# Gate and up matmuls in plain f32 with the router's columns beside them, and the softmax shifts of the attention loop redistributed by heads

## The chip, the cores and the metric

The kernel runs on the 8 cores of one Trainium2 chip. Each core computes one of the 8 batch elements and exchanges nothing with the others. The metric is the device time of the slowest core in microseconds (us). The profile shows one execution on its slowest core, core 7. "PE" is TensorE, "DVE" VectorE, "ACT" ScalarE, "POOL" GpSimd.

## The reference

One layer of cross attention and one of mixture of experts, on 256 tokens of width 128 in each batch element, all in float32. Cut to what matters:

```python
def attn(q, k, v, mask, ...):              # 16 heads of 8
    qh, kh, vh = split(q @ w_q.T + b_q), split(k @ w_k.T + b_k), split(v @ w_v.T + b_v)
    p = softmax(qh @ kh.T / sqrt(8) + mask)
    return merge(p @ vh) @ w_o.T + b_o

def ffn(x):                                # 16 experts of 64, shared one of 128
    scores = sigmoid(x @ router.T)         # bias, two best of four groups, four best experts
    tw = 2.5 * chosen / sum(chosen)
    g, u = x @ gate_w.T, x @ up_w.T        # every expert for every token
    return sum_e tw_e * ((silu(g_e) * u_e) @ down_e) + (silu(x @ sg) * (x @ su)) @ sd

x = x + attn(layernorm(x), ctx, ctx, ...)
x = x + ffn(layernorm(x))
```

## The kernel before

All five engines run one program each, written out by hand in order; an instruction waits on semaphores and everything behind it on its engine waits too.

**Loading.** SyncE loads `x`, waits for it, and then issues `middle` (mask, w_v, biases, w_o, router, routing bias), `w_gate_up` in two parts and `w_down`. ScalarE's queue loads `front` (ctx, w_k, w_q). `middle` gates the values projection, the first scores (they stand behind that projection on PE) and the first maximum.

**Attention loop.** Tokens lie in two tiles of 128 (t = 0, 1), heads in pairs. A unit u (0 to 15) is one tile and two heads, 128x512 scores; four units are a quad q (0 to 3). For each quad PE computes `scores(q)` (L418). DVE adds the mask and takes the row maximum, head by head (`maxima(u)`, L879: two instructions of 128x256 each with its maximum read out). The maximum is then subtracted by `shift(u)`, which exists on POOL (L300), ACT (L704, one instruction per head, which computes max minus score) and DVE (L893). `SHIFT_ON` says which engine does which unit. PE transposes the shifted unit (`turn(u)`, L434, four transposes), ACT takes the exponential from PSUM (`exps(u)`, L712), and PE multiplies with the values (`weigh(q, n)`, L449, n = 0, 1 for two units each). `turn(u)` also waits until `exps(u - 2)` has freed its PSUM bank. `keep_o` (ACT, last one on DVE), `turn_o` (PE) and `over_sums` (DVE) take the output of a quad, divide by the sum and lay it out by tokens; `turn_back`, `keep_o_t`, `project_o`, `residual` follow for a tile once its two quads are done. Tile 0's second layernorm (`variance2`, `centre2`, L923 on) and `turn_x(0)` come at the end of the loop.

**Weights in two halves.** f32r is a form of f32 that PE takes in one pass at less precision. So ACT rounds the gate and up weights to f32r (`high_weights(p)`, L734, five parts p = 0 to 4) and POOL subtracts the rounded ones from the originals (`low_weights(p)`, L317). Both are spread through the attention loop. The normalised x gets the same treatment: `keep_x2` on ACT and `low_x2` on DVE (L945).

**Feed-forward part.** Stage i (0 to 9) is tile t = i // 5 and part p = i % 5; part 0 is the shared expert (256 columns of gate and up together), the others 512 columns each. `gate_up(i)` (L499) makes three f32r matmuls: high by high, low weights by high x, high weights by low x. The router's logits have two plain f32 matmuls of their own (`route(t)`, L492) into `ps_chain[t]`, 16 columns. Then ACT `silu(i)`, DVE `hidden(i)`, a weighting by expert on DVE or POOL, PE `turn_hidden(i)`, ACT `keep_hidden(i)`, PE `project_down(i)`. `tanh(t)` on ACT starts the routing chain of 13 small DVE steps. A table load of ScalarE (`idle_silu`) stands between the last exponential and `tanh(0)`.

PE's order in the feed-forward part is L620 to L655, ACT's order is L758 to L825, DVE's begins at L1065.

Of the kernel before, what the change touches and what calls it, by code (L numbers as in the profile page):

```python
# [109 lines left out]
GATE_UP_HALVES = slice(0, gate_up_of(SECOND_LOAD).start), slice(gate_up_of(SECOND_LOAD).start, 2 * HIDDEN)  # L110
# [12 lines left out]
MIDDLE, MIDDLE_N = columns(mask=TT * S, w_v=D, b_v=D, b_o=D, w_o=D, router=E, b_e=E)  # L123


def build(nc, x, front, middle, w_gate_up, w_down, out):
# [5 lines left out]
    with es:  # L132
# [18 lines left out]
        wo_t, router_t, b_e = mid_sb[:, MIDDLE["w_o"]], mid_sb[:, MIDDLE["router"]], mid_sb[:, MIDDLE["b_e"]]  # L151
# [29 lines left out]
        x2_high, x2_low = sb("x2_high", [P, TT, P], f32r), sb("x2_low", [P, TT, P], f32r)  # L181
# [10 lines left out]
        gate_up_high, gate_up_low = sb("gate_up_high", [P, 2 * HIDDEN], f32r), sb("gate_up_low", [P, 2 * HIDDEN], f32r)  # L192
# [88 lines left out]
        def _(pool):  # L281
# [36 lines left out]
            def low_weights(p):  # L318

                pool.wait_ge(weights_high, p + 1)  # L320
                cols = gate_up_of(p)
                nc.gpsimd.tensor_tensor(gate_up_low[:, cols], gate_up_t[:, cols], gate_up_high[:, cols].bitcast(f32),  # L322
                                        ALU.subtract).then_inc(weights_low, 1)

# [31 lines left out]
        def _(pe):  # L356
# [135 lines left out]
            def route(t):  # L492

                pe.wait_ge(x2_low_ready, t + 1)
                nc.tensor.matmul(ps_chain[t][:, 0:E], x2_high[:, t, :].bitcast(f32), router_t, start=True, stop=False)
                nc.tensor.matmul(ps_chain[t][:, 0:E], x2_low[:, t, :].bitcast(f32), router_t, start=False, stop=True)\
                    .then_inc(logits_done, 1)

            def gate_up(i):  # L499
                t, p = divmod(i, PARTS)  # L500
                n = 2 * len(chunks_of(p)) * P
# [12 lines left out]
                if p == 0:  # L514
                    pe.wait_ge(x2_high_ready, t + 1)
                cols = gate_up_of(p)
                if i == STAGES - 1:
                    halves = [(gate_of(i), slice(cols.start, cols.start + n // 2)), (up_of(i), slice(cols.start + n // 2, cols.stop))]
                else:
                    halves = [(gate_up_banks[i % 4][:, 0:n], cols)]  # L520
                for out, cols in halves:
                    nc.tensor.matmul(out, x2_high[:, t, :], gate_up_high[:, cols], start=True, stop=False)  # L522
                    nc.tensor.matmul(out, x2_high[:, t, :], gate_up_low[:, cols], start=False, stop=False)  # L523
                    if p == 0:
                        pe.wait_ge(x2_low_ready, t + 1)
                    last = nc.tensor.matmul(out, x2_low[:, t, :], gate_up_high[:, cols], start=False, stop=True)  # L526
                last.then_inc(gate_up_done, 1)
# [106 lines left out]
            route(1)  # L634
# [23 lines left out]
        def _(act):  # L658
# [53 lines left out]
            def exps(u):  # L712
                act.wait_ge(turned, u + 1)
                mine = len(shifted_heads("A", u))

                for at, sign in ((slice(0, mine), -1.0), (slice(mine, 2), 1.0)):
                    if at.start < at.stop:
                        last = nc.scalar.activation(prob[:, u, at].rearrange("p n k s -> p (n k s)"),  # L718
                                                    ps_t[u % 2][:, at.start * S:at.stop * S], ACT.Exp, scale=sign)
                last.then_inc(exps_done, 1)  # L720
# [9 lines left out]
            def keep_x2(t):  # L730
                act.wait_ge(x2_turned, t + 1)
                nc.scalar.copy(x2_high[:, t, :], ps_chain[t][:, 0:P]).then_inc(x2_high_ready, 1)

            def high_weights(p):  # L734
                cols = gate_up_of(p)
                act.wait_ge(gate_up_loaded[p >= SECOND_LOAD], 16)
                nc.scalar.copy(gate_up_high[:, cols], gate_up_t[:, cols]).then_inc(weights_high, 1)  # L737
# [41 lines left out]
            high_weights(1)  # L779
# [3 lines left out]
            high_weights(2)  # L783
# [6 lines left out]
            high_weights(3)  # L790
# [37 lines left out]
        def _(dve):  # L828
# [64 lines left out]
            def shift(u):  # L893
# [3 lines left out]
                nc.vector.tensor_tensor(sco[:, u, at], sco[:, u, at], mx[:, u, at].unsqueeze(2).to_broadcast([P, len(heads), S]),  # L897
# [47 lines left out]
            def low_x2(t):  # L945

                dve.wait_ge(x2_high_ready, t + 1)
                nc.vector.tensor_tensor(x2_low[:, t, :], ps_chain[t][:, 0:P], x2_high[:, t, :].bitcast(f32), ALU.subtract)\
                    .then_inc(x2_low_ready, 1)
# [125 lines left out]
            shift(3)  # L1075
# [6 lines left out]
            shift(7)  # L1082
# [5 lines left out]
            shift(11)  # L1088
# [12 lines left out]
            low_x2(0)  # L1101
# [22 lines left out]
            low_x2(1)  # L1124
# [77 lines left out]
```

## Time and profile before

| | before |
|---|---|
| median of 2 runs | 51.77 us (50.39 to 53.15) |
| the profiled execution | 50.27 us, its slowest core's span 48.1 us |
| spans of the cores | 46.5 to 48.1 us |
| PE busy | 40.6 us (85%), 383 matmul instructions |
| PE weight loads busy | 31.1 us (65%) |
| DVE busy | 34.0 us (71%), 169 instructions |
| ACT busy | 30.8 us (64%), 75 instructions |
| POOL busy | 23.9 us (50%), 36 instructions |
| HBM read | 2.70 MB |

The span runs from the first to the last instruction of one core; the 50.27 us of the same execution has 2.2 us around it. The shares are averages over three stages: until about 11 us the core loads and projects, until about 30 us it is in the attention loop, and after that in the feed-forward part. Matmuls are pipelined, so what one costs its successors is read from the distance between two starts, and its duration in the profile is longer than that.

### The profile page before, as it was taken

The page shows a single profiled execution, that of the slowest core. Times are in us where ns is not written, and L with a number is a line of the kernel's source. Part 1 is how long each engine was busy: PE and PEld are TensorE (multiplying, and loading weights), DVE is VectorE, ACT ScalarE, POOL GpSimd, SP SyncE. Part 2 cuts the span into 40 slices and gives each one's busy share as a digit, 9 for nine tenths or more (in the row PEclk, how much of TensorE's full clock was granted, in tenths as well). Part 3 has the DMA queues.
Part 4 walks back from the last instruction along what each step waited for, and adds up shares of the span by engine and source line. Part 5 has one row for each costly group of instructions (what it writes and reads, how often), then busy time and mean ns, then how long its engine had stood idle before and what let it go on. Part 6 is the DMA issues. An engine that isn't in the chain of part 4 may idle for free.

```text
span 48.1 us, 1157 instructions; the slowest of 8 cores (46.5 to 48.1 us)
## 1 busy us (share of the span) xinstructions
PE 40.6 (85%) x383; PEld 31.1 (65%) x383; DVE 34.0 (71%) x169; ACT 30.8 (64%) x75; POOL 23.9 (50%) x36
## 2 busy tenths in 40 slices
PE   2999699197799899979989799999969999979900
PEld 1334267176788577748847587878849789959700
DVE  1009625309999999999999996389996998985020
ACT  0896358006589999997996899943659376084100
POOL 3992400052992979888987998600148000470000
PEclk9999999999999999999999999999999999999999
DMA  0650789999730000000000000000000000001001
GB/s 0 106 207 15 102 271 273 257 253 328 293 142 4 20 0 0 0 0 0 0 14 0 0 0 0 0 7 0 0 0 0 0 0 14 0 0 49 6 0 55
DMA packets 1157, 2.90 MB, mean 60 GB/s; under 512 B 128, under 2 KB 512, under 8 KB 1152
## 3 DMA queue, kind: packets, MB, share of 16 engines
q1 hardware_dynamic: 1008, 2.57, 19.3%
q10 hardware_dynamic: 144, 0.26, 1.7%
q8 instruction: 3, 0.05, 0.5%
q14 instruction: 2, 0.02, 0.1%
HBM read 2.70 MB, written 0.13 MB: 59 GB/s over the span
## 4 chain that ended last, share of the span: by engine, by line
PE 37%; DMA 18%; ACT 16%; DVE 12%; POOL 6%; issue 5%; DVEq 0%; ACTq 0%
DMA mid_sb<-middle 12%; PE ps_t L446 8%; ACT prob L718 8%; DMA x_in<-x 6%; POOL sco L304 4%; PE ps_s L561 4%; PE ps_c L561 4%; PE ps_s L430 3%; DVE sco L889 2%; PE ps_o L546 2%; PE ps_s L526 2%; PE ps_t L546 2%; PE ps_s L522 2%; ACT gate_up_high L737 2%; PE ps_s L523 2%
## 5 line engine op out<-in xcount | busy, mean ns | idle before, releaser
L889 DVE CUSTOM_DVE_ANT_0 sco<-ps_s,mid_sb 128x256 f32<-128x256 f32 x32 | 11.4, 418 | 2.0 <-PE ps_s L430 2.0
L304 POOL TENSOR_TENSOR sco<-sco,mx 128x512 f32<-128x512 f32 (+1 forms) x9 | 8.9, 993 | 2.9 <-DVE mx L889 2.8
L446 PE MATMUL ps_t<-ident,sco 128*128 128x128 f32 x64 | 8.9, 277 | 1.2 <-ACT sco L708 0.7
L718 ACT ACTIVATE prob<-ps_t 128x512 f32<-128x512 f32 (+1 forms) x17 | 9.0, 572 | 1.2 <-PE ps_t L446 1.0
L446 PEld LDWEIGHTS ps_t<-ident,sco 128*128 128x128 f32 x64 | 7.0, 141 | 2.4 <-POOL sco L304 1.3
L322 POOL TENSOR_TENSOR gate_up_low<-gate_up_t,gate_up_high 128x512 fp32r<-128x512 f32 (+1 forms) x5 | 7.2, 1442 | 0.9 <-ACT gate_up_high L737 0.9
L361 PE MATMUL ps_s<-zeros 128*128 128x512 bf16 (+1 forms) x12 | 4.6, 535 | 0.9 <-POOL zeros L282 0.9
L461 PE MATMUL ps_o<-prob,v_ext 128*32 128x128 f32 x128 | 4.9, 278 | 0.3 <-ACT prob L718 0.3
L708 ACT ACTIVATE sco<-sco,mx 128x256 f32<-128x256 f32 x7 | 3.3, 511 | 3.0 <-DVE mx L889 3.0
L330 POOL TENSOR_TENSOR hid_w<-hid,e_w 128x256 f32<-128x256 f32 x4 | 2.6, 670 | 5.1 <-DVE hid L1019 5.1
L749 ACT ACTIVATE g_act<-ps_s,rstd 128x256 f32<-128x256 f32 (+1 forms) x8 | 3.5, 453 | 2.1 <-PE ps_s L526 2.1
L461 PEld LDWEIGHTS ps_o<-prob,v_ext 128*32 128x32 f32 x128 | 3.0, 109 | 1.6 <-ACT prob L718 0.9
L897 DVE TENSOR_TENSOR sco<-sco,mx 128x512 f32<-128x512 f32 x4 | 3.9, 971 | 0.1
L522 PE MATMUL ps_s<-gate_up_high,x_high 128*128 128x512 f32 (+1 forms) x9 | 3.6, 397 | 0.0
L361 PEld LDWEIGHTS ps_s<-zeros 128*128 128x128 bf16 x12 | 1.5, 135 | 3.1 <-issue 2.2
L526 PE MATMUL ps_s<-gate_up_high,x_low 128*128 128x512 f32 (+1 forms) x9 | 3.2, 356 | 0.0
L310 POOL TENSOR_TENSOR rstd<-var,neg_half 128x1 f32<-128x1 f32 x2 | 1.1, 552 | 4.1 <-DVE var L933 4.1
L523 PE MATMUL ps_s<-gate_up_low,x_high 128*128 128x512 f32 (+1 forms) x9 | 3.1, 340 | 0.0
L737 ACT CAST gate_up_high<-gate_up_t 128x512 fp32r<-128x512 f32 (+1 forms) x5 | 2.9, 578 | 0.0
L315 POOL TENSOR_TENSOR x_bias<-x_in,mid_sb 128x256 f32<-128x256 f32 x1 | 0.7, 727 | 4.2 <-DMA mid_sb<-middle 4.2
L889 DVE DVE_READ_ACCUMULATOR2_ANT mx<- 128x1 f32 x32 | 2.6, 82 | 0.0
L561 PEld LDWEIGHTS ps_c<-down_t,hid_t 128*128 128x128 f32 x18 | 2.4, 191 | 0.2
(163 smaller groups left out, 92.0 us busy)
## 6 DMA issues: line engine op xcount, KB each, us to landing
gate_up_t<-w_gate_up SPq DMA_DIRECT2D x1, 768.0 KB, 9.1
down_t<-w_down SPq DMA_DIRECT2D x1, 576.0 KB, 10.1
mid_sb<-middle SPq DMA_DIRECT2D x1, 528.0 KB, 5.8
gate_up_t<-w_gate_up SPq DMA_DIRECT2D x1, 384.0 KB, 6.4
front_sb<-front ACTq DMA_DIRECT2D x1, 257.0 KB, 3.2
x_in<-x SPq DMA_DIRECT2D x1, 128.0 KB, 2.9
out<-y_sb SPq DMA_DIRECT2D x2, 64.0 KB, 1.6
```

The costliest lines, as they stand in the source:

```text
L304: nc.gpsimd.tensor_tensor(sco[:, u, at], sco[:, u, at], mx[:, u, at].unsqueeze(2).to_broadcast([P, len(heads), S]), ALU.subtract).then_inc ...
L322: nc.gpsimd.tensor_tensor(gate_up_low[:, cols], gate_up_t[:, cols], gate_up_high[:, cols].bitcast(f32), ALU.subtract).then_inc(weights_low, 1)
L361: nc.tensor.matmul(bank[:, 0:cols], zeros[:].to_broadcast([P, P]), zeros[:].to_broadcast([P, cols]), start=True, stop=True)
L446: last = nc.tensor.transpose(ps_t[u % 2][:, at:at + P], sco[:, u, n, k * P:(k + 1) * P], ident[:])
L461: last = nc.tensor.matmul(ps_o[r * ROWS:(r + 1) * ROWS, n * P:(n + 1) * P], v_ext[:, k, g * PER_QUAD + r, :], prob[:, first + r // 2, r % ...
L522: nc.tensor.matmul(out, x2_high[:, t, :], gate_up_high[:, cols], start=True, stop=False)
L523: nc.tensor.matmul(out, x2_high[:, t, :], gate_up_low[:, cols], start=False, stop=False)
L526: last = nc.tensor.matmul(out, x2_low[:, t, :], gate_up_high[:, cols], start=False, stop=True)
L561: last = nc.tensor.matmul(ps_down[t][min(p, 1)], hid_t[:, t, c, :], down_t[:, c, :], start=(c < 2), stop=(c == 0 or c == NC - 1))
L718: last = nc.scalar.activation(prob[:, u, at].rearrange("p n k s -> p (n k s)"), ps_t[u % 2][:, at.start * S:at.stop * S], ACT.Exp, scale=sign)
L889: nc.vector.tensor_tensor_reduce(out=sco[:, u, m, :], in0=ps_s[r][:, n * S:(n + 1) * S], in1=mask_sb[:, t, :], scale=1.0, scalar=LOWEST, o ...
L897: nc.vector.tensor_tensor(sco[:, u, at], sco[:, u, at], mx[:, u, at].unsqueeze(2).to_broadcast([P, len(heads), S]), ALU.subtract).then_inc ...
```

## The change

1. `gate_up(i)` makes one plain f32 matmul where it made three in f32r. `high_weights`, `low_weights`, `low_x2` and their buffers are gone; the matmuls wait for the loads themselves.
2. The 16 columns of the router's weights move from `middle` to `w_gate_up`, behind the shared expert's columns, so that `gate_up` of part 0 has 272 columns and gives the logits too. `route(t)` is gone. `tanh(t)` reads its logits from the gate and up bank and waits for that stage; the stage that takes the bank next waits for `tanh`.
3. `keep_x2(0)` moves from ACT to DVE; `keep_x2(1)` stays on ACT.
4. The shifts: DVE did units 3, 7, 11, 15 whole, ACT 5, 9, 13 whole, POOL 1, 2 and the even ones from 4 whole, and unit 0 was split. Now units 1, 4, 6, 8, 10, 12 are POOL's; units 0, 2, 3, 5, 7, 9, 11, 13, 14 are split, head 0 on ACT and head 1 on POOL; unit 15 is split between ACT and DVE. Every shift computes max minus score, so that `exps` is always a single instruction with scale -1. For this POOL's and DVE's subtraction takes the broadcast maximum as its first operand.
5. In PE's order `turn_o(0)` and `turn_o(1)` stand ahead of `scores(2)` and `scores(3)`, and `gate_up(0)` ahead of `turn_o(3)`.

```diff
-HEADS_ON = {"P": {"P": (0, 1)}, "A": {"A": (0, 1)}, "D": {"D": (0, 1)}, "S": {"A": (0,), "P": (1,)}, "T": {"D": (0,), "P": (1,)},
-            "U": {"A": (0,), "D": (1,)}}
-SHIFT_ON = "SPPDPAPDPAPDPAPD"
+HEADS_ON = {"P": {"P": (0, 1)}, "S": {"A": (0,), "P": (1,)}, "U": {"A": (0,), "D": (1,)}}
+SHIFT_ON = "SPSSPSPSPSPSPSSU"
...
-    return slice(chunks_of(p).start * 2 * P, chunks_of(p).stop * 2 * P)
+    return slice(chunks_of(p).start * 2 * P + (E if p else 0), chunks_of(p).stop * 2 * P + E)
...
+        def logits_of(t):
+
+            return gate_up_banks[t * PARTS % 4][:, 2 * P:2 * P + E]
...
-                nc.gpsimd.tensor_tensor(sco[:, u, at], sco[:, u, at], mx[:, u, at].unsqueeze(2).to_broadcast([P, len(heads), S]),
+                nc.gpsimd.tensor_tensor(sco[:, u, at], mx[:, u, at].unsqueeze(2).to_broadcast([P, len(heads), S]), sco[:, u, at],
                                         ALU.subtract).then_inc(shifted["P"], 1)
...
                 if t == 0:
-                    pe.wait_ge(weights_high, p + 1)
-                    pe.wait_ge(weights_low, p + 1)
+                    pe.wait_ge(gate_up_loaded[p >= SECOND_LOAD], 16)
...
+                if i >= 4 and (i - 4) % PARTS == 0:
+
+                    pe.wait_ge(r_tanh_ready, (i - 4) // PARTS + 1)
                 if p == 0:
-                    pe.wait_ge(x2_high_ready, t + 1)
+                    pe.wait_ge(x2_t_ready, t + 1)
...
-                    nc.tensor.matmul(out, x2_high[:, t, :], gate_up_high[:, cols], start=True, stop=False)
-                    nc.tensor.matmul(out, x2_high[:, t, :], gate_up_low[:, cols], start=False, stop=False)
-                    if p == 0:
-                        pe.wait_ge(x2_low_ready, t + 1)
-                    last = nc.tensor.matmul(out, x2_low[:, t, :], gate_up_high[:, cols], start=False, stop=True)
+                    last = nc.tensor.matmul(out, x2_t[:, t, :], gate_up_t[:, cols], start=True, stop=True)
...
+            turn_o(0)
             scores(2)
-            turn_o(0)
...
-            route(0)
+            gate_up(0)
             turn_o(3)
-            gate_up(0)
...
-                act.wait_ge(logits_done, t + 1)
+                act.wait_ge(gate_up_done, t * PARTS + 1)
```

ACT's new order in the loop (each line of before that is gone or new):

```diff
             exps(0)
+            shift(2)
             keep_queries(2)
             exps(1)
-            high_weights(0)
+            shift(3)
             exps(2)
             exps(3)
             shift(5)
-            high_weights(1)
             keep_o(0)
             exps(4)
             exps(5)
-            high_weights(2)
+            shift(7)
             exps(6)
             exps(7)
             shift(9)
             keep_o(1)
             exps(8)
             exps(9)
-            high_weights(3)
+            shift(11)
             exps(10)
             exps(11)
             keep_o_t(0)
             shift(13)
             keep_o(2)
+            shift(14)
             exps(12)
+            shift(15)
             exps(13)
-            high_weights(4)
             exps(14)
             exps(15)
-            keep_x2(0)
             idle_silu()
```

POOL's new order is shifts 0 to 14 without a gap, then `rsqrt2` and the weightings as before. DVE loses `shift(3)`, `shift(7)` and `shift(11)`, half of `shift(15)` and `low_x2`, and gains `keep_x2(0)` in the place of `low_x2(0)`.

## Rows read from the trace of the kernel before

**Rows 1.** The top of the page: span and busy time of each engine.

```profile
span 48.1 us, 1157 instructions; the slowest of 8 cores (46.5 to 48.1 us)
PE 40.6 (85%) x383; PEld 31.1 (65%) x383; DVE 34.0 (71%) x169; ACT 30.8 (64%) x75; POOL 23.9 (50%) x36
```

**Rows 2.** The chain that ended last, in order: start us, us, what.

```profile
3.61 5.84 DMA mid_sb<-middle
...
20.40 1.05 POOL sco L304
...
29.52 0.16 ACT x_high L732
...
42.24 0.48 ACT g_act L749
```

**Rows 3.** Windows by engine: stretch, length, busy time, clock, DMA share, GB/s.

```profile
17.21:21.49 4.28, 4.01 (x58) 3.01 (x59) 4.13 (x20) 4.27 (x10) 3.77 (x3) 1.00 0.00 0
21.49:26.16 4.67, 4.46 (x61) 3.41 (x61) 4.52 (x23) 4.02 (x10) 3.88 (x4) 1.00 0.02 4
```

**Rows 4.** Groups by line and shape: busy us, mean ns, idle before.

```profile
L718 ACT ACTIVATE prob<-ps_t 128x512 f32<-128x512 f32 x15 | 8.3, 598 | 0.7 <-PE ps_t L446 0.5
L304 POOL TENSOR_TENSOR sco<-sco,mx 128x512 f32<-128x512 f32 x8 | 8.3, 1040 | 1.5 <-DVE mx L889 1.3
L322 POOL TENSOR_TENSOR gate_up_low<-gate_up_t,gate_up_high 128x512 fp32r<-128x512 f32 x4 | 6.5, 1617 | 0.0
...
L708 ACT ACTIVATE sco<-sco,mx 128x256 f32<-128x256 f32 x7 | 3.3, 511 | 3.0 <-DVE mx L889 3.0
L304 POOL TENSOR_TENSOR sco<-sco,mx 128x256 f32<-128x256 f32 x1 | 0.6, 612 | 1.4 <-DVE mx L889 1.4
```

**Rows 5.** PE in order of time: start us, us, line, operation, count.

```profile
4.59 0.59 PE L366 MATMUL ps_s<-front_sb 128*128 128x256 f32 x2
...
14.24 0.51 PE L430 MATMUL ps_s<-k_pack,q_pack 32*128 32x256 f32 x8
...
20.74 0.64 PE L461 MATMUL ps_o<-prob,v_ext 128*32 128x128 f32 x16 [0.17 <-ACT prob L718]
21.49 1.09 PE L446 MATMUL ps_t<-ident,sco 128*128 128x128 f32 x8
...
28.29 0.60 PE L446 MATMUL ps_t<-ident,sco 128*128 128x128 f32 x4
...
34.90 0.27 PE L490 MATMUL ps_s<-ident,xc 128*128 128x128 f32 x1
35.54 0.44 PE L546 MATMUL ps_o<-ident,hid_w 128*128 128x128 f32 x2 [0.38 <-DVE hid_w L1043]
...
36.30 0.29 PE L495 MATMUL ps_s<-mid_sb,x_high 128*128 128x16 f32 x2
...
36.66 0.42 PE L546 MATMUL ps_t<-ident,hid_w 128*128 128x128 f32 x2
...
37.61 0.40 PE L522 MATMUL ps_t<-gate_up_high,x_high 128*128 128x512 f32 x1
37.84 0.39 PE L523 MATMUL ps_t<-gate_up_low,x_high 128*128 128x512 f32 x1
...
39.43 1.06 PE L561 MATMUL ps_c<-down_t,hid_t 128*128 128x128 f32 x8
```

**Rows 6.** ACT and DVE in order of time, and POOL's subtraction outside the loop.

```profile
26.86 1.09 ACT L718 ACTIVATE prob<-ps_t 128x512 f32<-128x512 f32 x2 [0.18 <-PE ps_t L446]
...
29.70 1.28 ACT L677 ACT_TABLE_LOAD   x1
...
10.81 0.42 DVE L889 CUSTOM_DVE_ANT_0 sco<-ps_s,mid_sb 128x256 f32<-128x256 f32 x1 [1.95 <-PE ps_s L430]
...
13.22 0.42 DVE L889 CUSTOM_DVE_ANT_0 sco<-ps_s,mid_sb 128x256 f32<-128x256 f32 x1
...
29.52 1.27 POOL L322 TENSOR_TENSOR gate_up_low<-gate_up_t,gate_up_high 128x512 fp32r<-128x512 f32 x1
```

More of the change, by code:

```diff
@@ L103, in gate_up_of @@
 def gate_up_of(p):
-    return slice(chunks_of(p).start * 2 * P, chunks_of(p).stop * 2 * P)
+    return slice(chunks_of(p).start * 2 * P + (E if p else 0), chunks_of(p).stop * 2 * P + E)
+GATE_UP_N = 2 * HIDDEN + E
 SECOND_LOAD = 2
-GATE_UP_HALVES = slice(0, gate_up_of(SECOND_LOAD).start), slice(gate_up_of(SECOND_LOAD).start, 2 * HIDDEN)
+GATE_UP_HALVES = slice(0, gate_up_of(SECOND_LOAD).start), slice(gate_up_of(SECOND_LOAD).start, GATE_UP_N)
 def columns(**widths):
@@ L122 @@
 FRONT, FRONT_N = columns(b_q=1, b_k=1, ctx=S, w_k=D, w_q=D)
-MIDDLE, MIDDLE_N = columns(mask=TT * S, w_v=D, b_v=D, b_o=D, w_o=D, router=E, b_e=E)
+MIDDLE, MIDDLE_N = columns(mask=TT * S, w_v=D, b_v=D, b_o=D, w_o=D, b_e=E)
 def build(nc, x, front, middle, w_gate_up, w_down, out):
@@ L180, in build @@
         xc2 = sb("xc2", [P, TT, D])
-        x2_high, x2_low = sb("x2_high", [P, TT, P], f32r), sb("x2_low", [P, TT, P], f32r)
+        x2_t = sb("x2_t", [P, TT, P])
         r_tanh, sig, sig_rstd, sc = sb("r_tanh", [P, TT, E]), sb("sig", [P, TT, E]), sb("sig_rstd", [P, TT, E]), sb("sc", [P, TT, E])
@@ L316, in _ @@
                 .then_inc(x_bias_ready, 1)
[L318 to L323, printed above, removed]
             def weigh_hidden(i):
@@ L336, in _ @@
             shift(2)
-            low_weights(0)
+            shift(3)
             shift(4)
+            shift(5)
             shift(6)
-            low_weights(1)
+            shift(7)
             shift(8)
+            shift(9)
             shift(10)
-            low_weights(2)
+            shift(11)
             shift(12)
+            shift(13)
             shift(14)
-            low_weights(3)
             rsqrt2(0)
-            low_weights(4)
             rsqrt2(1)
@@ L490, in turn_x @@
                 nc.tensor.transpose(ps_chain[t][:, 0:P], xc2[:, t, :], ident[:]).then_inc(x2_turned, 1)
-            def route(t):
-                pe.wait_ge(x2_low_ready, t + 1)
-                nc.tensor.matmul(ps_chain[t][:, 0:E], x2_high[:, t, :].bitcast(f32), router_t, start=True, stop=False)
-                nc.tensor.matmul(ps_chain[t][:, 0:E], x2_low[:, t, :].bitcast(f32), router_t, start=False, stop=True)\
-                    .then_inc(logits_done, 1)
             def gate_up(i):
                 t, p = divmod(i, PARTS)
-                n = 2 * len(chunks_of(p)) * P
+                cols = gate_up_of(p)
+                n = cols.stop - cols.start
                 if t == 0:
-                    pe.wait_ge(weights_high, p + 1)
-                    pe.wait_ge(weights_low, p + 1)
+                    pe.wait_ge(gate_up_loaded[p >= SECOND_LOAD], 16)
                 if i < 3:
@@ L603, in _ @@
             turn(9)
+            turn_o(1)
             scores(3)
-            turn_o(1)
             turn(10)
@@ L633, in _ @@
             gate_up(5)
-            route(1)
             turn_hidden(2)
@@ L713, in exps @@
                 act.wait_ge(turned, u + 1)
[L714 to L719, printed above, removed]
+                last = nc.scalar.activation(prob[:, u].rearrange("p n k s -> p (n k s)"), ps_t[u % 2][:], ACT.Exp, scale=-1.0)
                 last.then_inc(exps_done, 1)
@@ L731, in keep_x2 @@
                 act.wait_ge(x2_turned, t + 1)
[L732 to L737, printed above, removed]
+                nc.scalar.copy(x2_t[:, t, :], ps_chain[t][:, 0:P]).then_inc(x2_t_ready, 1)
             def tanh(t):
-                act.wait_ge(logits_done, t + 1)
+                act.wait_ge(gate_up_done, t * PARTS + 1)
                 act.wait_ge(half_ready, t + 1)
-                nc.scalar.activation(r_tanh[:, t, :], ps_chain[t][:, 0:E], ACT.Tanh, scale=rstd2_half[:, t:t + 1]).then_inc(r_tanh_ready, 1)
+                nc.scalar.activation(r_tanh[:, t, :], logits_of(t), ACT.Tanh, scale=rstd2_half[:, t:t + 1]).then_inc(r_tanh_ready, 1)
             def silu(i):
@@ L772, in _ @@
             exps(0)
+            shift(2)
             keep_queries(2)
             exps(1)
-            high_weights(0)
+            shift(3)
             exps(2)
@@ L782, in _ @@
             exps(5)
-            high_weights(2)
+            shift(7)
             exps(6)
@@ L789, in _ @@
             exps(9)
-            high_weights(3)
+            shift(11)
             exps(10)
@@ L943, in half_rstd, with keep_x2 @@
                 nc.vector.tensor_scalar(rstd2_half[:, t:t + 1], rstd2[:, t:t + 1], 0.5, None, ALU.mult).then_inc(half_ready, 1)
[L945 to L949, printed above, removed]
+            def keep_x2(t):
+                dve.wait_ge(x2_turned, t + 1)
+                nc.vector.tensor_copy(x2_t[:, t, :], ps_chain[t][:, 0:P]).then_inc(x2_t_ready, 1)
             def half_bias():
@@ L1074, in _ @@
             maxima(3)
-            shift(3)
             values()
@@ L1081, in _ @@
             maxima(7)
-            shift(7)
             over_sums(0)
@@ L1087, in _ @@
             maxima(11)
-            shift(11)
             over_sums(1)
@@ L1100, in _ @@
             over_sums(2)
-            low_x2(0)
+            keep_x2(0)
             half_rstd(0)
@@ L1178 @@
     up = _np.concatenate([a["ffn_sh_up_w"], a["ffn_up_w"].reshape(E * I, D)])
-    w_gate_up = _np.concatenate([w[features_of(p)] for p in range(PARTS) for w in (gate, up)]).T
+    rows = [w[features_of(p)] for p in range(PARTS) for w in (gate, up)]
+    w_gate_up = _np.concatenate([*rows[:2], a["ffn_router_weight"], *rows[2:]]).T
     w_down = _np.concatenate([a["ffn_sh_down_w"].T, a["ffn_down_w"].transpose(0, 2, 1).reshape(E * I, D)])
```

19 lines of the change are left out of this document (6 added, 13 removed).

## The prediction

> **What bounds the kernel now.** I read the page first: no engine is idle enough or busy enough on average to be the answer, PE with 85% comes nearest [rows 1]. So I went through the chain of waits. Its first large piece is the load of `middle`, 5.84 us [rows 2], then it changes engine in every unit of the attention loop, and in the feed-forward part it stays mostly on PE.
>
> The windows over two quads of the loop show why no single engine is to blame: in 4.28 us PE is busy 4.01, DVE 4.13, ACT 4.27 and POOL 3.77 [rows 3]. Busy time counts overlapping tails. PE's starts say more. From `turn(4)` at 17.21 to `turn(8)` at 21.49 it stands still twice. Before `weigh(1, 1)` at 20.74 the profile shows 0.17 of idle time, waiting for an exponential, and before `turn(8)` 0.11 (20.74 plus 0.64 is 21.38), waiting for POOL's shift (20.40 plus 1.05 is 21.45) [rows 2, 5]. Each time another 0.07 is the tail of the matmul before, which a successor without a wait overlaps. That makes 0.24 and 0.18, and 3.86 us of PE's own pace in the 4.28. The first gap is a path PE to ACT to PE, the second one is a path DVE to POOL to PE. The reader should see that the change shortens the second path and leaves the first, and that the whole loop can give back at most 0.42 us per quad.
>
> In the feed-forward part PE has one visible gap, 0.38 us ahead of `turn_hidden(1)` at 35.54 (waiting for DVE), and from there to the end of `gate_up(9)` it runs without one; `silu(9)` at 42.24 takes over [rows 2, 5].
>
> **The matmuls.** A f32r matmul of 512 columns takes 0.23 us from start to start (37.61 to 37.84), three of them 0.70 [rows 5]. A plain f32 matmul is two instructions. For 256 columns both together last 0.59 with a last one of 0.38, so one pass takes 0.21 (L366); for 128 columns eight passes of L561 last 1.06 with a last one of 0.275, so 0.112 each [rows 5]. The cost is linear in columns: 512 columns are two passes of about 0.43, and 0.87 is my value (bounds 0.84, twice two passes of L366, and 0.90, eight passes of 0.112). So a routed stage costs PE 0.17 more, not less. Part 0 goes from three f32r matmuls of 256 columns, half of 0.23 each (0.35), to 272 columns, about 0.47. `gate_up(9)`, two halves of 256, goes from six times 0.115 (0.69) to four passes (0.87), about 0.17 more. `route(t)` gives back about 0.36 us per tile (in the second, from 36.30 to 36.66) [rows 5].
>
> The Trainium skill has a rule that speaks against the change here: its page FP8 and Floating Point Precision, section TensorE Precision Notes, says that true FP32 takes four passes through the array. Read as four of the f32r passes, a routed stage would cost 0.92, or 0.22 more than before, and the sum below would come out 0.2 higher. The rows agree with it but for the overhead of an instruction, since two longer instructions stand for the four.
>
> **The load.** `middle` falls from 1056 to 1040 columns, 1.5% of 5.84 us, 0.09 at most [rows 2]. It shares the engines with the loads behind it, so I take 0.05 (bounds 0 and 0.09). The first part of `w_gate_up` grows by as much and is not needed until 30 us.
>
> **The loop, worked through.** DVE is relieved of three whole shifts and half of a fourth, POOL of five subtractions (four of them 1.62 each [rows 4]), ACT of five roundings. ACT gains shifts of one head: 2, 3, 7, 11, 14, 15 (and loses one head each in 5, 9, 13). An exponential is 0.60, and 0.49 from start to start (1.09 for two) [rows 4, 6]. A shift of one head on ACT is 0.51 [rows 4], and with the same overlap of 0.11 it is 0.40 from start to start. Heads of the maximum come every 0.344 us (10.81 to 13.22 are seven) [rows 6].
> - Quad 0: `scores(1)` stays at 14.24, since PE's projections, not the shifts, precede it [rows 5]. DVE, without `shift(3)`, starts `maxima(4)` when they end, 14.24 plus 0.51, so 14.8. But `shift(3)`'s first head is now ACT's, behind `exps(1)` and after `keep_queries(2)`: about 14.93 to 15.44. `turn(3)` starts at 15.5 where 14.24 plus `scores(1)` and the four transposes of `turn(2)` (0.5) made it 15.2; its exponential is turned at 16.1 and ends at 16.75, `weigh(0, 1)` takes 0.57, and `turn(4)` starts at 17.35, 0.14 later than before.
> - Quad 1: POOL has 2 whole and 2 half shifts, 2 x 1.04 plus 2 x 0.61, 3.3 us [rows 4], against a period of about 4.1. `shift(8)` would end at 21.0, so the 0.18 gap goes. ACT's `shift(7)` ends 19.49, `turn(7)` is due at 19.56: just in time. `exps(7)` still holds `weigh(1, 1)`. `turn(8)` at 21.44 (21.49 before).
> - Quad 2: the same, but then `exps(11)`, `keep_o_t(0)` and `project_o(0)` stand in line on ACT and PE as before (this quad takes 4.67 [rows 3]). `turn(11)` now starts when ACT's `shift(11)` ends, 23.6; its exponential, behind `exps(10)`, ends at 24.9, the copy at 25.1, and `project_o(0)` and `weigh(2, 1)` take one more us. `turn(12)` at 26.10 (26.16 before).
> - Quad 3: ACT does `keep_o(2)`, then a head of `shift(14)` before `exps(12)` and one of `shift(15)` before `exps(13)`: 0.4 each, in the place of a rounding that came after. `exps(12)` moves from 26.86 [rows 6] to 26.91, `exps(13)` from 27.35 (26.86 plus 0.49) to 27.82. `turn(15)`, which waits for `exps(13)`, moves from 28.29 [rows 5] to 28.46. `exps(15)` ends at about 29.69, 0.17 later than before, and `keep_x2(0)`, which took the chain's 0.16 after it [rows 2], is off ACT. So the table load starts where it did, 29.70 [rows 6].
>
> The loop's sum: 0.0, and what DVE and POOL gain is slack. Its bounds are minus 1.2 (0.42 a quad, all gaps gone in almost three quads) and the POOL rival below. `gate_up(0)` now precedes `tanh(0)`, but it ends near 31.0, inside the table load and its dummy activation. If that cover were gone it would cost its 0.47.
>
> **The feed-forward part, worked through.** `turn_back(1)` hangs on DVE's `over_sums(3)` and stays. `gate_up(2)`, 0.17 longer and started 0.09 earlier (PE waits there for DVE now, not DVE's result for PE), makes `project_o(1)` 0.08 late. `gate_up(3)` and `gate_up(4)` add 0.17 each and their start 0.03: `turn_x(1)` at 34.90 [rows 5] becomes 35.35. Queued behind it on ACT are `keep_x2(1)` (to 35.92) and `silu(3)`. PE's idle 0.38 absorbs most of that: `turn_hidden(1)` comes at 35.62 for 35.54, `gate_up(5)` at 35.95 for 35.74. Without `route(1)` PE then reaches `turn_hidden(2)` at about 36.6, as before (36.66 [rows 5]), and POOL's weighting holds it there. From there all is PE: stages 6, 7, 8 at 0.17 each, 0.51, and `gate_up(9)` 0.17. With the rounding of the steps before, 0.65 us later than now, carried by `silu(9)` and everything behind it to the end.
>
> **Sum.** Minus 0.05 plus 0.0 plus 0.65 is plus 0.6 us: span 48.1 to 48.7, the profiled execution's 50.27 to 50.9 us. The 50.27 lies just under the lower of the two timed runs (50.39), and their median of 51.77 is lifted by one run of 53.15; the upper end of my range takes that in.
>
> **Rivals.**
> - *POOL's subtraction gets slower with the broadcast operand first, and POOL becomes the bound (slower).* Every shift measured has the broadcast second, 1.04. The nearest POOL row without a broadcast is L322, 1.27 once the loop is over and 1.62 in the mean of four, so 1.73 in the other three [rows 4, 6]. With half shifts at 0.59 of a whole one the four of a quad fit into 4.1 us up to 1.29 us per whole shift; so 1.27 costs only 0.1. At 1.45 a quad takes 4.6, plus 0.5 in each of almost three: 52.1. At 1.73 `turn(14)` would wait for POOL until 30.1: plus 2.5, 53.4. For it: the operand order is not in the trace. Against it: the same two reads are made, and DVE's two-operand shifts, beside which L322 was slow, are gone. I take 1.04. A sentence by itself: the Trainium skill, GPSIMD Engine Reference, section on elementwise cycle accounting, puts the cost down to two reads sharing one port (about 2.6 cycles an element), in which the order plays no part. The 1.04 fits that.
> - *PE closes its gaps in the loop (faster loop).* With DVE and POOL ahead, the loop might run at PE's 3.86 per quad if ACT keeps up. Against: the wait for `exps(7)` is untouched. Minus 0.8 to 1.2 with the plus 0.65: 49.7 to 50.1. That is still within 2%; to be faster by more, the late PE work must also be hidden.
> - *The lateness of `turn_x(1)` isn't absorbed.* If the 0.45 reaches tile 1's `tanh` and routing too, the part ends 1.1 late: 51.4.
> - *Nothing comes of the slower matmuls*, because transfers of work to ACT and DVE bound that part: 50.2. PE's run without gaps from 35.54 speaks against it.
>
> **Chances.** The forecast 0.50, POOL 0.18, PE's pace 0.14, not absorbed 0.10, nothing 0.08. A difference of 2% (1.0 us) is about what a measurement of this kernel can tell from none. Slower by more: POOL's 0.14 (the prices above 1.4), 0.09 of the unabsorbed one, and 0.05 of the forecast's upper edge: 0.28. Faster by more: 0.08, from PE's pace with some of the feed-forward part hidden. Within 2%: 0.64. The range goes from 49.8 (PE's pace) to 52.9 (POOL at about 1.6 or a run like the 53.15 in the median).
>
> **What the profile after would show.** Right: `gate_up` instructions of 512 columns in pairs about 0.43 apart; POOL's shift at 1.04; DVE with idle time in the loop, `turn(8)` within 0.15 of 21.4, the table load at 29.7 within 0.2; `turn_x(1)` near 35.35; `gate_up(9)` ending near 42.85. Wrong: a POOL shift over 1.29, a loop period under 4.0 or over 4.2, PE idle before `gate_up(6)` to `gate_up(8)`.

## The result and the profile after

The changed kernel is slower. Against the runs of before on the same chips its ratio is 1.0157, with a 95% interval of 1.0088 to 1.0227; a second series gave 1.0208 (1.0141 to 1.0275). Both intervals lie above 1, and both have 1.02 inside, so whether it is slower by more than 2% is open. The median is 52.01 us of 11 runs (50.62 to 54.66), before 50.25 of 10 (49.87 to 54.33); both contain executions that were slower than the rest, some of them with a core at a lower granted clock; the ratios leave these executions out, and the rows and stretches below leave out such cores. The profiled execution took 50.43 us (50.27 before). I forecast 50.9 us and no difference of 2%.

The top of the page after, its slowest core being core 4 (first line the span, second busy time by engine), answers to [rows 1]:

```profile
span 48.6 us, 1111 instructions; the slowest of 8 cores (47.3 to 48.6 us)
PE 41.9 (86%) x364; PEld 28.5 (59%) x364; DVE 30.4 (63%) x165; ACT 29.4 (60%) x71; POOL 19.4 (40%) x37
```

DVE lost 3.6 us of work, POOL 4.5, ACT 1.4, PE gained 1.3, and the time rose. Spans hide how much, because when the load of `middle` lands differs from core to core: the first row maximum starts between 9.06 and 10.41 us on the eight cores after, between 9.21 and 10.81 before. From that instruction on the cores agree within 0.05 us. So I measure from the first maximum on DVE to the start of the last result on DVE. These are the two rows of core 4 after:

```profile
10.40 0.42 DVE L863 CUSTOM_DVE_ANT_0 sco<-ps_s,mid_sb 128x256 f32<-128x256 f32 x1 [1.40 <-PE ps_s L428]
...
46.35 0.35 DVE L1035 SCALAR_TENSOR_TENSOR y_sb<-ps_s,e_rec,x_shared 128x128 f32<-128x128 f32 x1 [1.76 <-PE ps_s L547]
```

That is 35.95, and 34.95 before: 1.0 us more, 2.0% of 50. The marks between are turns of the loop and the table load on ACT, and in the feed-forward part `turn_hidden(1)` and `silu(9)`. PE after, in order of time:

```profile
16.97 1.09 PE L444 MATMUL ps_t<-ident,sco 128*128 128x128 f32 x8
...
18.65 1.21 PE L444 MATMUL ps_t<-ident,sco 128*128 128x128 f32 x8
...
21.12 1.09 PE L444 MATMUL ps_t<-ident,sco 128*128 128x128 f32 x8
...
25.84 1.09 PE L444 MATMUL ps_t<-ident,sco 128*128 128x128 f32 x8
27.39 0.63 PE L444 MATMUL ps_t<-ident,sco 128*128 128x128 f32 x4 [0.45 <-ACT prob L698]
...
28.27 0.63 PE L444 MATMUL ps_t<-ident,sco 128*128 128x128 f32 x4
...
35.23 0.27 PE L488 MATMUL ps_s<-ident,xc 128*128 128x128 f32 x1
35.56 0.44 PE L535 MATMUL ps_o<-ident,hid_w 128*128 128x128 f32 x2
...
37.71 1.02 PE L515 MATMUL ps_t<-gate_up_t,x_t 128*128 128x512 f32 x2
38.57 0.38 PE L535 MATMUL ps_o<-ident,hid_w 128*128 128x128 f32 x2
```

ACT after:

```profile
18.64 0.51 ACT L692 ACTIVATE sco<-sco,mx 128x256 f32<-128x256 f32 x1
19.34 1.15 ACT L698 ACTIVATE prob<-ps_t 128x512 f32<-128x512 f32 x2 [0.20 <-PE ps_t L444]
...
26.66 0.59 ACT L698 ACTIVATE prob<-ps_t 128x512 f32<-128x512 f32 x1
27.13 0.51 ACT L692 ACTIVATE sco<-sco,mx 128x256 f32<-128x256 f32 x1
27.53 1.11 ACT L698 ACTIVATE prob<-ps_t 128x512 f32<-128x512 f32 x2
...
29.55 1.28 ACT L661 ACT_TABLE_LOAD   x1
...
42.83 0.47 ACT L723 ACTIVATE g_act<-ps_s,rstd 128x256 f32<-128x256 f32 x1 [2.02 <-PE ps_s L515]
```

| stretch | before | forecast | after |
|---|---|---|---|
| first maximum to `turn(4)` | 6.40 | 6.54 | 6.57 |
| `turn(4)` to `turn(8)` | 4.28 | 4.09 | 4.15 |
| `turn(8)` to `turn(12)` | 4.67 | 4.66 | 4.72 |
| `turn(12)` to the table load | 3.54 | 3.60 | 3.71 |
| first maximum to table load | 18.89 | 18.89 | 19.15 |
| table load to `turn_hidden(1)` | 5.84 | 5.92 | 6.01 |
| `turn_hidden(1)` to `silu(9)` | 6.70 | 7.27 | 7.27 |
| `silu(9)` to the last result | 3.52 | 3.52 | 3.52 |

The windows after, with busy times by engine in the order PE, PEld, DVE, ACT, POOL, answer to [rows 3]; the last one is the stretch behind `turn_hidden(1)`:

```profile
16.97:21.12 4.15, 4.04 (x63) 2.97 (x59) 3.04 (x17) 3.40 (x7) 2.96 (x4) 1.00 0.00 0
21.12:25.84 4.72, 4.56 (x66) 3.37 (x62) 3.54 (x20) 3.56 (x8) 3.76 (x6) 1.00 0.02 3
...
35.56:42.79 7.23, 7.23 (x39) 5.12 (x40) 5.91 (x33) 3.84 (x12) 2.03 (x3) 1.00 0.01 2
```

In these two quads DVE has a quarter of the time free now (3.04 of 4.15 and 3.54 of 4.72 are busy), and the period hardly moved. In the last window PE is busy 7.23 of 7.23.

### The profile page after: what moved, and what is told of

It reads as the page before. It is cut to its first block, busy times and chain, and to the rows that moved or that the text cites. A ratio compares the mean times of both kernels' runs of the same rounds, so it can differ in the third digit from the quotient of the medians.

```text
span 48.6 us, 1111 instructions; the slowest of 8 cores (47.3 to 48.6 us)
## 1 busy us (share of the span) xinstructions
PE 41.9 (86%) x364; PEld 28.5 (59%) x364; DVE 30.4 (63%) x165; ACT 29.4 (60%) x71; POOL 19.4 (40%) x37
## 4 chain that ended last, share of the span: by engine, by line
PE 52%; DMA 17%; ACT 17%; DVE 6%; issue 3%; DVEq 0%
PE ps_t L444 12%; PE ps_s L515 12%; DMA mid_sb<-middle 11%; ACT prob L698 9%; PE ps_o L459 6%; DMA x_in<-x 6%; PE ps_s L547 4%; PE ps_c L547 4%; ACT sco L692 4%; PE ps_s L428 3%; PE ps_t L535 2%; PE ps_o L535 2%; PE ps_t L515 2%; PE ps_o L412 1%; PE ps_s L474 1%
## 5 line engine op out<-in xcount | busy, mean ns | idle before, releaser
L308 POOL TENSOR_TENSOR sco<-mx,sco 128x256 f32<-128x256 f32 (+1 forms) x15 | 11.4, 786 | 4.8 <-DVE mx L863 4.7
L698 ACT ACTIVATE prob<-ps_t 128x512 f32<-128x512 f32 x16 | 9.2, 597 | 1.8 <-PE ps_t L444 1.8
L515 PE MATMUL ps_s<-gate_up_t,x_t 128*128 128x512 f32 (+2 forms) x18 | 7.6, 512 | 0.0
L692 ACT ACTIVATE sco<-sco,mx 128x256 f32<-128x256 f32 x10 | 5.1, 509 | 2.4 <-DVE mx L863 2.4
L515 PEld LDWEIGHTS ps_s<-gate_up_t,x_t 128*128 128x128 f32 x18 | 2.9, 190 | 0.9 <-issue 0.7
L729 ACT COPY hid_t<-ps_o 128x256 f32<-128x256 f32 x4 | 1.5, 374 | 1.7 <-PE ps_o L535 1.7
L729 ACT COPY hid_t<-ps_t 128x256 f32<-128x256 f32 (+1 forms) x5 | 1.7, 349 | 1.2 <-PE ps_t L535 1.2
L547 PE MATMUL ps_s<-down_t,hid_t 128*128 128x128 f32 x18 | 2.5, 275 | 0.0
L547 PE MATMUL ps_c<-down_t,hid_t 128*128 128x128 f32 x18 | 2.4, 275 | 0.0
L547 PEld LDWEIGHTS ps_s<-down_t,hid_t 128*128 128x128 f32 x18 | 2.3, 192 | 0.1
```

The lines of the kernel that those rows point to most:

```text
L308: nc.gpsimd.tensor_tensor(sco[:, u, at], mx[:, u, at].unsqueeze(2).to_broadcast([P, len(heads), S]), sco[:, u, at], ALU.subtract).then_inc ...
L515: last = nc.tensor.matmul(out, x2_t[:, t, :], gate_up_t[:, cols], start=True, stop=True)
L692: last = nc.scalar.activation(sco[:, u, n, :], sco[:, u, n, :], ACT.Identity, bias=mx[:, u, n:n + 1], scale=-1.0)
L698: last = nc.scalar.activation(prob[:, u].rearrange("p n k s -> p (n k s)"), ps_t[u % 2][:], ACT.Exp, scale=-1.0)
L729: nc.scalar.copy(hid_t[:, t, chunks.start:chunks.stop, :].rearrange("p c s -> p (c s)"), turn_banks[i % 2][:, 0:len(chunks) * P]).then_inc ...
```

## The experiments

Every run below is read by the same marks. The first three numbers are us from the first maximum to the table load, from there to `silu(9)`, and from there to the last result. The ratio in the line of e2 and e11, which are the same kernel, is that of e11; e2 and e7 have none of their own.

| kernel | loop | to `silu(9)` | end | sum | ratio to before (95%) |
|---|---|---|---|---|---|
| before | 18.89 | 12.55 | 3.52 | 34.95 | |
| changed | 19.15 | 13.27 | 3.52 | 35.94 | 1.0157, again 1.0208 |
| e1 old shifts | 18.54 | 13.28 | 3.53 | 35.35 | 1.0073 (1.0031 to 1.0116) |
| e2, e11 heads on DVE | 18.40 | 13.28 | 3.52 | 35.20 | 1.0009 (0.9957 to 1.0061) |
| e3 only 14, 15 on DVE | 18.81 | 13.28 | 3.55 | 35.64 | 1.0121 (0.9988 to 1.0254) |
| e4 three f32r matmuls | 19.15 | 12.48 | 3.52 | 35.15 | 1.0026 (0.9970 to 1.0081) |
| e5 shifts alone | 20.46 | 12.55 | 3.52 | 36.52 | 1.0374 (1.0294 to 1.0454) |
| e6 one f32r matmul | 19.14 | 11.27 | 4.10 | 34.51 | 0.9848 (0.9786 to 0.9910) |
| e7 e6 and heads on DVE | 19.57 | 11.26 | 4.48 | 35.32 | none |
| e9 e7, rounding on ACT | 18.40 | 11.27 | 4.10 | 33.77 | 0.9777 (0.9732 to 0.9821) |
| e10 halves for tile 1 | 18.40 | 14.38 | 3.54 | 36.3 | 1.0258 (1.0209 to 1.0307) |

**e1: the shifts undone.**

```diff
-SHIFT_ON = "SPSSPSPSPSPSPSSU"
+SHIFT_ON = "SPPDPAPDPAPDPAPD"
```

and the calls of `shift` on each engine to match.

> The changed kernel with the distribution of the shifts of before (DVE has units 3, 7, 11, 15 whole, ACT 5, 9, 13), the plain f32 matmuls kept. Measured from the start of the first row maximum on DVE to the start of the last result, before is 34.95 us and the changed kernel 35.94 on every core, 18.89 and 19.15 of it up to the table load. My theory: the loop's 0.26 are the heads of shifts that ACT gained, and without the weight subtractions the old distribution would have gained time. So the table load starts about 18.5 us after the first maximum (0.6 earlier than changed, 0.4 earlier than before), the rest stays at 13.27 to silu(9), in all 35.3. Rival: the loop's loss comes from the operand order, from turn_o ahead of scores, or from the single exponential, all of which stay here; then the table load is at 18.9 or later and the whole is 35.7 or more.

18.54 and 35.35: my theory to 0.05. The two kernels differ in the distribution of the shifts alone, so the redistribution cost 0.61 us. It is not the operand order, nor `turn_o` ahead of `scores`, nor the single exponential, which all stayed. The loop without weight subtractions and with the old shifts beats the loop before by 0.35.

**e2 and e11: ACT's new heads given to DVE.**

```diff
-SHIFT_ON = "SPSSPSPSPSPSPSSU"
+HEADS_ON |= {"T": {"D": (0,), "P": (1,)}}
+SHIFT_ON = "SPSTPSPTPSPTPSTT"
```

Head 1 of unit 15 goes to POOL with it, and the calls of `shift` move to match.

> The changed kernel with head 0 of units 3, 7, 11, 14, 15 on DVE and not on ACT (head 1 of 15 goes to POOL). My theory: the loop is bound by a path through PE and ACT, in which ACT's head of shift(7) and shift(11) stands between two exponentials and those of 14 and 15 ahead of exps(12) and exps(13). Taking them off ACT gains 0.1 to 0.2 per quad and 0.3 to 0.4 in the last: the table load at 18.4 us after the first maximum for 19.15, in all 35.2 for 35.94. Rival (PE alone is the bound at 4.1 us per quad, whoever shifts): the table load stays within 0.15 of 19.15.

> The kernel with head 0 of units 3, 7, 11, 14, 15 on DVE once more, for its ratio to before. From its trace, 35.20 us from the first maximum to the last result for 34.95, plus 0.25 us: ratio 1.005.

18.40 and 35.20, as expected, and a ratio of 1.0009, whose interval holds the 1.005 that I expected. PE in this kernel, `turn(6)` and `turn(7)`, and `turn(8)`:

```profile
18.34 1.09 PE L446 MATMUL ps_t<-ident,sco 128*128 128x128 f32 x8
20.74 1.09 PE L446 MATMUL ps_t<-ident,sco 128*128 128x128 f32 x8
```

The eight transposes of units 6 and 7 last 1.09 where they lasted 1.21 in the changed kernel. There `turn(7)` waited for ACT's head of `shift(7)`: it started 0.06 later, and behind the wait its first transpose no longer overlapped the one before, so that it ended 0.12 later. By stretches this kernel has 6.29, 4.08, 4.66 and 3.37, so 0.28 of the gain lies before `turn(4)` (the head of `shift(3)`), 0.07 and 0.06 in the two middle quads, and 0.34 in the last.

**e3: only units 14 and 15.** `SHIFT_ON = "SPSSPSPSPSPSPSTT"`.

> The changed kernel with only units 14 and 15 moved off ACT (head 0 on DVE, head 1 on POOL). My theory puts most of the loop's loss into the last quad, where ACT's two heads delay exps(12), exps(13) and with them turn(14) and turn(15), which wait for a PSUM bank: table load at 18.8 us after the first maximum for 19.15, in all 35.6. Rival (turn(15) is late because of what precedes the last quad): 19.1, in all 35.9.

18.81, as expected. All of the gain, 0.34, lies behind `turn(12)`; the rest of the loop keeps the times of the changed kernel. Its interval of the ratio is too wide to say more than the trace does.

**e4: the price of the matmuls alone.**

```diff
-    last = nc.tensor.matmul(out, x2_t[:, t, :], gate_up_t[:, cols], start=True, stop=True)
+    if p == 0: ...  # as changed
+    else:
+        for k in range(3):
+            last = nc.tensor.matmul(out, x2_r[:, t, :], gate_up_r[:, cols], start=(k == 0), stop=(k == 2))
```

> The changed kernel with three f32r matmuls again in the routed stages (p = 1 to 4), all three of the rounded weights and the rounded x, so the low halves are left out and the product counts three times; part 0 with the router stays plain f32. DVE rounds the weights in its idle time in the loop. This prices the matmuls alone. My theory: from the table load to silu(9) it takes 13.27 us in the changed kernel and 12.55 before, and the difference is the passes on PE (0.86 against 0.70 in a stage, 4 stages behind turn_hidden(1) and the rest ahead). So 12.6 to 12.7, in all 35.3 for 35.94. Rival (the part is late because of waits: keep_x2(1) and silu(3) behind a late turn_x(1), or tanh reading the gate and up bank): 13.0 or more, in all 35.7 or more.

12.48: the feed-forward part gives back 0.79 us, 0.07 more than it had lost. From `turn_hidden(1)` to `turn_hidden(2)`, where `route(1)` stood, it takes 1.03 here for 1.12 in the kernel before. PE in this kernel, stages 6 and 7:

```profile
35.81 0.96 PE L525 MATMUL ps_s<-gate_up_r,x_r 128*128 128x512 f32 x3
36.61 0.85 PE L525 MATMUL ps_t<-gate_up_r,x_r 128*128 128x512 f32 x3
```

Three passes last 0.85 with the tail of the last, where two plain ones last 1.02. `tanh` still reads the gate and up bank here, and `keep_x2(1)` still stands on ACT ahead of `silu(3)`, so neither is where the 0.72 went; what is late in that part of the changed kernel is late because of the passes.

**e5: the shifts moved, the weight halves kept.** The kernel before with the new `SHIFT_ON`, POOL's subtractions behind shifts 3, 7, 11 and 14.

> The kernel before with only the second part of the change: the new distribution of the shifts by heads in the loop, while the rounding on ACT and the subtraction of weights on POOL stay. Each theory starts from 18.89 us from the first maximum to the table load. My theory: POOL then has 3.3 us of shifts and 1.7 of subtraction per quad, 5.0 against a period of 4.3, and becomes the bound of quads 1 and 2; the table load comes at 19.9 to 20.4, in all about 36.2 for 34.95. Rival (POOL is far from being a bound, since the loop is the path PE, ACT, PE): 19.2 to 19.4, in all 35.4, about what the changed kernel shows.

20.46, a little beyond my range, and far from the rival. POOL:

```profile
15.47 3.19 POOL L304 TENSOR_TENSOR sco<-sco,mx 128x512 f32<-128x512 f32 x4
18.61 1.28 POOL L322 TENSOR_TENSOR gate_up_low<-gate_up_t,gate_up_high 128x512 fp32r<-128x512 f32 x1
19.89 3.19 POOL L304 TENSOR_TENSOR sco<-sco,mx 128x512 f32<-128x512 f32 x4
...
24.30 2.19 POOL L304 TENSOR_TENSOR sco<-sco,mx 128x512 f32<-128x512 f32 x3
```

POOL runs without a gap, at 4.42 us a quad and not 5.0: the subtraction takes 1.28 here, where three of four took 1.73 before. But the quads took 4.52 and 4.99, longer than POOL's 4.42, and `shift(12)`, which starts at 24.30 and takes 1.04, was done well before `turn(12)` at 26.08. The chain that ended last passes POOL ahead of `turn(4)`, and in quad 1 it runs over ACT and PE:

```profile
15.51 1.01 POOL sco L304
16.52 0.04 issue
16.56 0.67 PE ps_t L452 x4
...
17.26 1.25 ACT prob L724 x3
18.51 0.40 ACT sco L714
18.90 0.51 ACT gate_up_high L743
19.41 1.05 ACT prob L724 x3
...
20.51 0.64 PE ps_o L467 x16
```

So the rival missed the time, but my mechanism was not the right one either: behind `exps(5)` ACT makes the new head of a shift and then a rounding before `exps(6)`, and that is what the chain shows in quads 1 and 2. That the time came near my range was luck. By stretches the loss is 0.41 before `turn(4)`, 0.24 and 0.32 in the two middle quads and 0.60 in the last. Without part 1 of the change, which takes the roundings off ACT and the subtractions off POOL, part 2 costs 1.57. No run separates ACT's share in that from POOL's.

**e6: one f32r matmul.** As e4 with a single pass.

> The changed kernel with a single f32r matmul of rounded weights and rounded x in the routed stages (p = 1 to 4), so the low halves of both are left out there; part 0 with the router stays plain f32. 0.23 us a stage for 0.86. If PE's passes are the bound all through the feed-forward part, the four stages behind turn_hidden(1) give back 2.5 us and it ends at 10.8 from the table load to silu(9). My theory is that DVE becomes the bound soon: its chain of tile 1 has 5.9 us of work in the 7.2 between turn_hidden(1) and silu(9). So 12.0 to 12.3 for 13.27, in all 34.8. Rival (waits that the passes do not touch): over 12.8.

I was wrong on the size: 11.27, for my 12.0 to 12.3, though 0.58 of it came back behind `silu(9)` (4.10 for 3.52), so the sum of 34.51 is 0.3 from my 34.8. PE is no longer the bound; it waits for DVE's weighting, here ahead of `turn_hidden(1)`, `turn_hidden(4)` and `turn_hidden(6)`:

```profile
35.14 0.44 PE L545 MATMUL ps_o<-ident,hid_w 128*128 128x128 f32 x2 [0.61 <-DVE hid_w L1033]
...
37.66 0.44 PE L545 MATMUL ps_t<-ident,hid_w 128*128 128x128 f32 x2 [0.37 <-DVE hid_w L1033]
...
41.12 0.44 PE L545 MATMUL ps_t<-ident,hid_w 128*128 128x128 f32 x2 [0.28 <-DVE hid_w L1033]
```

**e7 and e9: both edits together, and who rounds the weights.** In e7 DVE rounds them (as in e4 and e6); in e9 ACT does:

```diff
             shift(5)
+            high_weights(1)
             keep_o(0)
...
             silu(0)
+            high_weights(4)
```

> The edits of the last one (one f32r matmul in the routed stages, the low halves of weights and x left out there) and heads of the shifts on DVE in place of ACT for units 3, 7, 11, 14, 15. If the loop and the feed-forward part are independent, the gains add: 0.7 from the loop and 1.1 from the matmuls, in all 34.1 for 35.94. If DVE, which now also rounds the weights, becomes the bound of the loop, the loop's part shrinks: 34.5 or more.

> One f32r matmul in the routed stages again (the low halves of weights and x are left out there), heads of the shifts on DVE for units 3, 7, 11, 14, 15, but the weights are rounded by ACT (behind its shifts of 5, 9, 13 and behind silu(0)) and not by DVE. The two edits together, with DVE rounding, gave 19.57 us from the first maximum to the table load, where 18.40 and 19.14 came with each alone. Theory: DVE's instructions with two SBUF inputs, and its copies from SBUF to SBUF, take 0.8 to 1.0 us beside a POOL shift for 0.42 without one, so that DVE, late by that, became the bound. With ACT rounding the table load is back at 18.4 to 18.5, silu(9) 11.3 after it, in all 33.9, a ratio to before near 0.975. Rival (ACT is the bound of the loop as soon as it does more than shifts and exponentials): 18.9 or more.

e7 missed the sum of the gains, 34.1, and came out at 35.32, on the side where DVE is the bound: its loop of 19.57 is longer than with either edit alone. DVE in it, a head of a shift and a rounding (the second, beside POOL's shifts):

```profile
16.53 0.98 DVE L879 TENSOR_TENSOR sco<-mx,sco 128x256 f32<-128x256 f32 x1
17.44 0.83 DVE L936 CAST gate_up_r<-gate_up_t 128x512 fp32r<-128x512 f32 x1
```

The last head of a shift on DVE in the changed kernel, with POOL idle, takes 0.42, and e7's first rounding 0.41. With a head and a rounding in each quad DVE's maxima come late, and POOL waits for them; POOL's shifts of quad 2, in e7 and then in e9:

```profile
19.41 3.37 POOL L311 TENSOR_TENSOR sco<-mx,sco 128x512 f32<-128x512 f32 x4 [1.42 <-DVE mx L871]
18.67 3.37 POOL L312 TENSOR_TENSOR sco<-mx,sco 128x512 f32<-128x512 f32 x4 [0.71 <-DVE mx L880]
```

e9, with the rounding off DVE, is back at 18.40, and its 33.77 is the sum of the parts to 0.01. It beats both kernels (0.9777), at the price that the routed experts lose the low halves.

**e10: the full precision, with the halves for tile 1 alone.** Stages 6 to 9 with high and low halves, POOL subtracting after the loop.

```diff
+            low_weights(1)
+            low_weights(2)
+            low_weights(3)
             rsqrt2(1)
             weigh_hidden(2)
             weigh_hidden(3)
+            low_weights(4)
```

> All of the computation, nothing left out. Heads of the shifts on DVE for units 3, 7, 11, 14, 15; tile 0's stages in plain f32; tile 1's routed stages (6 to 9) with three f32r matmuls of high and low halves, the weights rounded by ACT in its idle time and subtracted by POOL after the loop, where POOL is idle. Expected by the price of the passes: stages 6, 7, 8 give back 0.16 each and 9 gives 0.16, so 12.6 to 12.7 from the table load to silu(9) for 13.27; with 18.4 to 18.5 before it and 3.52 after, 34.6 in all, 0.35 less than before (34.95): ratio 0.993. If POOL's subtraction comes too late for the weightings of tile 0 or for gate_up(6): 35.0 or more.

It missed by 1.7 us, and not by the way its rival had it: POOL was in time. DVE, then POOL, in this kernel (core 0):

```profile
29.63 1.22 DVE L978 TENSOR_SCALAR sig<-r_tanh 128x16 f32<-128x16 f32 x1 [0.52 <-ACT r_tanh L751]
...
37.41 1.08 DVE L1055 TENSOR_TENSOR hid_w<-hid,e_w 128x256 f32<-128x256 f32 x1
...
27.09 3.74 POOL L330 TENSOR_TENSOR gate_up_low<-gate_up_t,gate_up_high 128x512 fp32r<-128x512 f32 x3
...
36.89 1.31 POOL L330 TENSOR_TENSOR gate_up_low<-gate_up_t,gate_up_high 128x512 fp32r<-128x512 f32 x1
```

A DVE instruction on 16 columns, 0.18 long in the changed kernel, takes 1.22 and ends when POOL's third subtraction does (27.09 plus 3.74 is 30.83). The whole routing chain behind it is 1.0 late, and the weighting of stage 4, on which PE waits, is held once more, 1.08 for 0.43. Together that is the 1.7: 1.04 ahead of `turn_hidden(1)` and 0.65 behind it.

> The changed kernel itself beside the kernel before on this chip. The traces give 0.99 us more on every core from the first maximum to the last result; if the load of the first 10 us is the same in both, the ratio is 1.020. If the smaller middle load gives something back, it is 1.015 to 1.018.

e8, the changed kernel again, gave the 1.0208 already told, with the same stretches to 0.02 us. Its interval does not separate my 1.020 from the 1.015 to 1.018 of a load that gives something back.

## Why the prediction was wrong, step by step

- **The verdict.** "Within 2%" had my 0.64, and +0.6 us was my sum. From the first maximum on, the sum is +1.0. The step that failed is "The loop's sum: 0.0": it is +0.26. The feed-forward part is +0.72 for my +0.65. Of the signs that I had set, the table load missed its own: 0.26 late, for at most 0.2. I also took 2% for what a measurement can tell; the interval came out at 0.7% to either side, so a forecast of +0.6 us, 1.2%, was a forecast of slower that I filed under no change.
- **Quad 0** was right: +0.17 for +0.14, the head of `shift(3)` on ACT. e2 takes it away and gives back 0.28; that is more than the 0.17, because the kernel before had the whole of `shift(3)` on DVE and e2 has one head of it there.
- **Quads 1 and 2**: "ACT's `shift(7)` ends 19.49, `turn(7)` is due at 19.56: just in time" failed. ACT started `shift(7)` at 18.64 and ended it at 19.15, which is 2.18 after `turn(4)` for my 2.14, and in e2, where nothing holds it, `turn(7)` starts 2.17 after `turn(4)` for my 2.21. So the 0.07 of slack was not there, and `turn(7)` started at 2.23. In quad 2 I had `turn(11)` wait for ACT's head and put the cost of that at nothing. The price was about 0.06 in each of the two quads, shown by e2 against e3.
- **The last quad** was +0.17 for my +0.06. The cause, ACT's heads of units 14 and 15, was right and e3 shows it (0.34). Most of what I missed was the step from ACT to PE. I let `turn(14)` start 0.04 after `exps(12)`; it started 0.14 after (26.66 plus 0.59 is 27.25, PE at 27.39), and likewise `turn(15)` after `exps(13)`.
- **The matmuls** were right: two passes 0.43 apart (37.71 to 38.57 is 0.86 for both), `turn_hidden(1)` to `silu(9)` 7.27 as forecast, `turn_x(1)` 5.68 after the table load for 5.65. e4 shows that the passes are the cause. The four passes that the Trainium skill's page FP8 and Floating Point Precision, section TensorE Precision Notes, gives would make 0.92 at 0.23 each, an estimate; the trace has 0.86.
- **`project_o(1)`** came 0.16 late for 0.08 (32.96 is 3.41 behind the table load, and it was 3.25), which DVE's chain passed on to `turn_hidden(1)`: the 0.08 missing from the feed-forward part. PE's gap did absorb the rest of `turn_x(1)`'s 0.48.
- **The load**: 0.05 can't be seen beside a spread of 1.4 to 1.6 us between cores.
- **The rivals.** POOL's operand order costs nothing; the two groups of POOL's shifts after, beside [rows 4]:

```profile
L308 POOL TENSOR_TENSOR sco<-mx,sco 128x512 f32<-128x512 f32 x6 | 6.2, 1040 | 3.3 <-DVE mx L863 3.3
L308 POOL TENSOR_TENSOR sco<-mx,sco 128x256 f32<-128x256 f32 x9 | 5.5, 616 | 1.4 <-DVE mx L863 1.4
```

PE's own pace of 3.86 was not reached by any of these kernels (4.08 in e2, with ACT relieved). "Nothing comes of the slower matmuls" fell with the window in which PE is busy 7.23 of 7.23.

## What to carry to other kernels

Before work is taken from the busiest engine, follow one unit through the pipeline: here the unit ran PE, ACT, PE, and relief for DVE and POOL bought slack, while one head more on ACT per quad went straight onto the path. An engine that runs without a gap need not be on that path, as POOL in e5 shows. The plain f32 matmul that replaced three f32r ones saved preparation (with the old shifts the loop is 0.35 shorter) and cost PE time (0.72 in the feed-forward part), so here it was a loss; it pays where the preparation, more than PE, is late. And a step that is "just in time" by less than the delays between engines, here 0.04 to 0.14 us, is late.

## What the runs showed of the hardware that I had not expected

DVE and POOL hold each other up by whole instructions. A DVE subtraction of 128x256 from SBUF is 0.42 us alone and 0.98 beside POOL's shifts; a rounding of 128x512 is 0.41 alone and 0.83 beside them; a 16-column instruction from SBUF to SBUF waited 1.0 us for a POOL subtraction to end. POOL pays too: its subtraction of 128x512 is 1.28 in e5, where DVE has no whole shifts, and 1.73 in the kernel before. DVE's maxima, which read PSUM and one operand in SBUF, stay at 0.42 in all kernels. The Trainium skill's page SBUF — State Buffer, section SBUF: two separate sides, has the rule: GpSimd shares one pair of ports with DVE when DVE runs in a two-port mode, or when it has two SBUF inputs and GpSimd's instruction reads SBUF too; the pair is an exclusive lock, held for the whole instruction, and the loser blocks. The traces agree, with the numbers above. The 1.27 and 1.73 of L322, which I took in the prediction as prices that another order of the operands might have, were one price without and with that wait.
